# A fused attention, mixer and expert kernel: context parts two groups ahead, left sides on VectorE, expert splits and transpositions reordered

### What is the reference?

```python
def xattn(x, latents, mask, ...):              # x: context, latents: normed tokens
    xn, ln = layernorm(x), layernorm(latents)
    q = ln @ Wq.T
    kv = concatenate([xn @ Wkv.T, ln @ Wlkv.T], axis=1)
    k, v = kv[..., :INNER], kv[..., INNER:]    # 4 heads of 64
    attn = einsum('bhid,bhjd->bhij', rmsnorm(q) * SCALE, rmsnorm(k))
    attn = softmax(where(full_mask, attn, -max))
    return einsum('bhij,bhjd->bhid', attn, v) @ Wo.T + bo

def mixer(x, ...):                             # RWKV6
    delta = shifted - x
    mus = tanh((x + delta * mu0) @ W_x0.T) @ W_x2 + x_bias
    r, k, v, g, w = projections of x + delta * mu_i
    w = -exp(w)
    def step(S, (r_t, k_t, v_t, w_t)):
        kv = k_t[..., :, None] * v_t[..., None, :]
        o_t = einsum('bhk,bhkv->bhv', r_t, S + u * kv)
        return exp(w_t)[..., None] * S + kv, o_t
    o = layernorm_by_head(scan(step)) * gn_weight + gn_bias
    return (o * silu(g)) @ W_o.T

def ffn(x, ...):                               # 16 experts, top 4 in 2 of 4 groups, and a shared one
    inter = silu(x @ gate_proj) * (x @ up_proj)
    return routed_sum(inter @ down_proj) + shared(x)

x = x + xattn(ctx, layernorm(x), mask, ...)
x = x + mixer(layernorm(x), ...)
x = x + ffn(layernorm(x), ...)
```

### Which lines change?

On GpSimd and ScalarE the context parts are made two groups ahead instead of one. The row of deviations is turned and copied at step 3 of an image (counted from 0) instead of at steps 4 and 5, ahead of the latents' output, and the waits on the shared bank follow. The five left sides of the mixer's levels go from GpSimd to VectorE, each ahead of the right sides of its level. The first expert parts on GpSimd go from ahead of the head norm's rates to behind them, between the rates of the expert norm. On TensorE both halves of the gated output are transposed before the first is projected.

```diff
--- before.py
+++ after.py
@@ -477,10 +477,11 @@
             latent_rms(0)
             latent_rms(1)
             split_rest(0)
+            split_rest(1)
             for u in range(groups):
                 b, g = divmod(u, NG)
-                if u + 1 < groups:
-                    split_rest(u + 1)
+                if u + 2 < groups:
+                    split_rest(u + 2)
                 if g == 2 and b + 1 < B:
                     context_scales(b + 1, 1)
                 key_scales(u)
@@ -516,14 +517,6 @@
             pool.memset(rblk[1], 0.0).then_inc(r_zero, 1)
             pool.wait_ge(r_zero, 2)
 
-            pool.wait_ge(kk_evac, 1)
-            for lv in range(1, LEVELS):
-                if lv in (1, 3):
-                    pool.wait_ge(e_act, NT * (lv // 3 + 1))
-                left = lambda v: v.rearrange("p (n s m) -> p n s m", s=2, m=1 << lv)[:, :, 0]
-                pool.tensor_tensor(left(ex[:, lv, :]), left(ex[:, lv, :]), left(rkT), ALU.mult).then_inc(left_ready, 1)
-                pool.wait_ge(left_ready, lv)
-
             pool.wait_ge(dc_evac, 1)
             pool.wait_ge(v_evac, 2)
             pool.wait_ge(tok_T, 3)
@@ -539,17 +532,16 @@
                 pool.wait_ge(ed_high, e + 1)
                 pool.tensor_tensor(down_part[e % 2][1], ed[:, e, :], down_part[e % 2][0].bitcast(F32), ALU.subtract).then_inc(ed_low, 1)
 
-            gate_up_low(0)
-            gate_up_low(1)
-            down_low(0)
-
             for h in range(2):
                 pool.wait_ge(gn_var, h + 1)
                 part = slice(2 * H * h, 2 * H * (h + 1))
                 then(pool.tensor_scalar(hs[:, 2, part], hs[:, 1, part], 1.0 / DH, LN_EPS, ALU.mult, ALU.add))
                 pool.tensor_tensor(hs[:, 2, part], hs[:, 2, part], neg_half[:, 0:2 * H], ALU.pow).then_inc(gn_r, 1)
+            gate_up_low(0)
             rstd(4)
+            gate_up_low(1)
             rstd(5)
+            down_low(0)
             for e in range(NE + 1):
                 if e + 2 < NE + 1:
                     gate_up_low(e + 2)
@@ -625,10 +617,8 @@
                 pe.wait_ge(ctx_ready, 2 * (b + 1))
                 if b == 1:
                     pe.wait_ge(ls_evac, 1)
-                elif b == 2:
-                    pe.wait_ge(mbc_evac, 1)
                 elif b:
-                    pe.wait_ge(olat_evac, b - 2)
+                    pe.wait_ge(mbc_evac, b - 1)
                 to = misc if b else ps[5]
                 nc.tensor.transpose(to[0:FULL + 1, 0:P], csd[:], ident[:]).then_inc(sdT_mm, 1)
 
@@ -724,7 +714,9 @@
 
             def latent_out(b):
 
-                if b + 1 < B:
+                if b + 3 < B:
+                    pe.wait_ge(sdT_evac, b + 4)
+                elif b + 1 < B:
                     pe.wait_ge(mbc_evac, b + 2)
                 else:
                     pe.wait_ge(o_evac, 2 * b)
@@ -736,8 +728,6 @@
 
                 pe.wait_ge(y_evac, b + 1)
                 pe.wait_ge(olat_evac, b + 1)
-                if b + 3 < B:
-                    pe.wait_ge(sdT_evac, b + 4)
                 if b == 5:
                     pe.wait_ge(tok_T_evac, 3)
                 for c in range(2):
@@ -808,8 +798,8 @@
                     project(1, misc[:, D:2 * D])
                 if g == 0 and b == B:
                     project(2, ps[5][:, 0:D])
-                if g == 3 and 2 <= b <= B + 1:
-                    latent_out(b - 2)
+                if g == 3 and b + 1 < B:
+                    turn_sd(b + 1)
                 if g == 5 and 2 <= b <= B + 1:
                     turn_sum(b - 2)
                 if g == 6 and 2 <= b <= B + 1:
@@ -820,8 +810,8 @@
                     turn_max(b - 1)
                 if g == 2 and 1 <= b <= B:
                     spread_max(b - 1)
-                if g == 4 and b + 1 < B:
-                    turn_sd(b + 1)
+                if g == 3 and 2 <= b <= B + 1:
+                    latent_out(b - 2)
                 if g == 4 and b == 7:
                     pe.wait_ge(olat_evac, 6)
                     turn_tokens(0, misc)
@@ -967,9 +957,10 @@
             own_values(1)
             weigh(0)
             weigh(1)
-            for half in range(2):
-                turn_gated(half)
-                project_mixer(half)
+            turn_gated(0)
+            turn_gated(1)
+            project_mixer(0)
+            project_mixer(1)
             pe.wait_ge(v_evac, 2)
             turn_tokens(2, ps[0])
 
@@ -1152,16 +1143,15 @@
             evac_sd(0)
             evac_queries()
             split_high(0)
+            split_high(1)
             for j in range(4):
                 fold_high_part(j)
             for u in range(steps):
                 b, g = divmod(u, NG)
-                if g == 5 and b + 1 < B:
-                    evac_sd(b + 1)
                 if g == 5 and b == 7:
                     evac_tokens(0, misc)
-                if u + 1 < groups:
-                    split_high(u + 1)
+                if u + 2 < groups:
+                    split_high(u + 2)
                 if u < groups:
                     scale_context(u)
                 if 0 <= u - SUM < groups:
@@ -1178,6 +1168,8 @@
                     evac_heads(b - 2)
                 if g == 2 and 1 <= b <= B:
                     evac_max(b - 1)
+                if g == 3 and b + 1 < B:
+                    evac_sd(b + 1)
 
             act.wait_ge(mixer_in, MIXER)
             first_tanh(0)
@@ -1536,6 +1528,13 @@
             dve.wait_ge(kk_evac, 1)
             V.scalar_tensor_tensor(ruk[:], rT[:], bonus[:, 0:1], rkT[:], ALU.mult, ALU.mult).then_inc(ruk_ready, 1)
 
+            def left_side(lv):
+
+                if lv == 3:
+                    dve.wait_ge(e_act, 2 * NT)
+                left = lambda v: v.rearrange("p (n s m) -> p n s m", s=2, m=1 << lv)[:, :, 0]
+                V.tensor_tensor(left(ex[:, lv, :]), left(ex[:, lv, :]), left(rkT), ALU.mult).then_inc(left_ready, 1)
+
             def right_side(lv):
 
                 if lv in (1, 3):
@@ -1592,11 +1591,14 @@
                 dve.wait_ge(res_add, 3 + half)
                 norm_tokens(4 + half, acc, big)
 
+            dve.wait_ge(e_act, NT)
+            left_side(1)
             right_side(1)
             dve.wait_ge(a_zero, 1)
             for lv in range(LEVELS):
                 pick_weights(lv)
                 if lv + 2 < LEVELS:
+                    left_side(lv + 2)
                     right_side(lv + 2)
             variance(0)
             variance(1)
```

### Where does the old version spend its time?

How to read it: one execution, slowest core, us unless ns; L and a number is a source line. 1 busy time by engine, 2 the same in 40 slices (tenths; PEclk the granted TensorE clock), 3 DMA queues, 4 the chain that set the end, 5 groups by cost and what they waited for, 6 DMA issues and landing times.

```text
span 533.8 us, 6522 instructions
## 1 busy us (share of the span) xinstructions
PE 456.2 (85%) x2108; PEld 356.9 (67%) x2108; DVE 371.3 (70%) x850; ACT 217.5 (41%) x471; POOL 269.0 (50%) x261
## 2 busy tenths in 40 slices
PE   3787669889998999989999998885996867879996
PEld 0464446668876878778777787762374746668885
DVE  5746575787887788887876676524679435887676
ACT  0235433535552564545545544321233014344551
POOL 5443866658567468576485563001464120445550
PEclk9999896989996999999999999897999756999999
DMA  8605851051051051501400001910000000000001
GB/s 246 169 1 139 235 138 50 1 137 47 7 135 48 7 132 49 133 6 51 93 2 1 2 1 26 406 71 0 1 0 0 1 0 1 0 2 1 1 1 41
DMA packets 23590, 31.74 MB, mean 59 GB/s; under 512 B 2674, under 2 KB 19268, under 8 KB 23556
## 3 DMA queue, kind: packets, MB, share of 16 engines
q1 hardware_dynamic: 23556, 31.32, 20.8%
HBM read 30.69 MB, written 0.52 MB: 58 GB/s over the span
## 4 chain that ended last, share of the span: by engine, by line
PE 36%; DVE 27%; POOL 22%; issue 9%; ACT 3%; DMA 1%; SPq 0%; DVEq 0%; POOLq 0%; ACTq 0%
PE bank L564 34%; POOL kr L469 14%; DVE kss L1357 5%; DVE arena L1369 4%; DVE arena L1405 4%; POOL split_b L463 3%; POOL crs L440 2%; DVE kguard L1360 2%; DVE arena L1565 1%; DVE big L1287 1%; DVE arena L1551 1%; DMA mask_in<-in_p_mask 1%; DVE st L1277 1%; POOL rs L431 1%; DVE split_b L1622 1%
## 5 line engine op out<-in xcount | busy, mean ns | idle before, releaser
L564 PE MATMUL bank<-keyq,split_b 96*128 96x512 f32 (+2 forms) x828 | 199.0, 391 | 30.0 <-POOL split_b L463 20.9
L564 PEld LDWEIGHTS bank<-keyq,split_b 96*128 96x128 f32 (+2 forms) x828 | 146.4, 195 | 68.9 <-POOL split_b L463 28.9
L469 POOL TENSOR_TENSOR kr<-kguard,neg_half 128x8 f32<-128x8 f32 (+1 forms) x56 | 87.0, 1553 | 97.1 <-DVE kguard L1360 96.7
L564 PE MATMUL bank<-arena 128*128 128x193 f32 (+4 forms) x528 | 103.8, 342 | 9.5 <-ACT arena L1106 4.5
L564 PEld LDWEIGHTS bank<-arena 128*128 128x128 f32 (+2 forms) x528 | 89.4, 198 | 21.2 <-issue 9.4
L1369 DVE TENSOR_TENSOR arena<-bank,kr 128x512 f32<-128x512 f32 (+1 forms) x56 | 36.6, 653 | 52.9 <-POOL kr L469 52.9
L1099 ACT ACTIVATE arena<-bank 128x512 f32<-128x512 f32 (+1 forms) x56 | 31.7, 566 | 98.6 <-PE bank L564 98.5
L463 POOL TENSOR_TENSOR split_b<-arena,split_b 98x512 fp32r<-98x512 f32 (+1 forms) x56 | 65.1, 1162 | 9.7 <-ACT split_b L1082 9.7
L564 PE MATMUL bank<-split_b,keyq 128*128 128x512 f32 x204 | 52.1, 407 | 0.0
L564 PEld LDWEIGHTS bank<-split_b,keyq 128*128 128x128 f32 x204 | 39.3, 199 | 7.9
L1357 DVE TENSOR_REDUCE kss<-arena 128x8 f32<-128x512 f32 (+1 forms) x56 | 35.8, 639 | 10.7 <-ACT arena L1099 10.6
(11 more groups left out here) (214 smaller groups left out, 578.0 us busy)
## 6 DMA issues: line engine op xcount, KB each, us to landing
arena<-in_p_ctxT SPq DMA_DIRECT2D x8, 1200.8 KB, 8.7
arena<-in_ctx SPq DMA_DIRECT2D x16, 576.0 KB, 4.5
arena<-in_p_experts SPq DMA_DIRECT2D x1, 2688.0 KB, 18.2
arena<-in_p_experts SPq DMA_DIRECT2D x1, 2304.0 KB, 11.9
arena<-in_p_experts SPq DMA_DIRECT2D x1, 1536.0 KB, 6.5
X<-in_x SPq DMA_DIRECT2D x1, 512.0 KB, 4.0
arena<-in_t_Wlkv SPq DMA_DIRECT2D x1, 512.0 KB, 8.9
out<-arena SPq DMA_DIRECT2D x4, 128.0 KB, 1.8
```

Source lines behind the costliest of these rows:

```text
L469: pool.tensor_tensor(kr[0:r, n % 2, 0:k], kg_[0:r, n % 2, 0:k], neg_half[0:r, 0:4 * k].rearrange("p (t h) -> p t h", h=H), ALU.pow).then_i ...
L564: return nc.tensor.matmul(out_, l, r, start=start, stop=stop, skip_group_check=shared)
```

### How long did it take before?

| | us |
|---|---|
| median of 3 runs | 533.01 (532.64 to 538.74) |
| profiled execution | 535.57 |
| its span | 533.8 |
| PE, PEld busy | 456.2, 356.9 |
| DVE, POOL, ACT busy | 371.3, 269.0, 217.5 |

### What was expected?

The prediction took TensorE's waits for GpSimd's low parts to bound the attention stage and VectorE's chain the mixer levels. It summed 12 + 0.4 + 2.5 = 15 us saved, so 518 us, range 508 to 529.

### What happened to the run time?

New time over old: 0.9898, so faster.

Over 20 runs each the changed kernel takes 531.28 us (median) and the kernel before 536.84 us; the ratio is 0.9898, with a 95% interval of 0.9875 to 0.992. (The 533.01 us ahead is the median of the first three of those runs.) So the change makes it about 1.0% faster, 5.5 us, where 15 us were forecast; 531.28 us lies above the range given (508 to 529).

The account below looks back on a forecast made before the run.

Parts of the forecast that it names:

- the attention stage: TensorE's waits for GpSimd's low parts, 20.9 us, should mostly go with parts made one group earlier; 12 us counted.
- the next link: At the attention stage's start, without context sums, rates, norm and free score bank would soon hold TensorE; hence 12 of 20.9 us.
- The way to the slower side: ScalarE stands for a late deviations row, up to 3.3 us at seven borders; about 541 us; chance of slower 0.05.
- The mixer's levels: VectorE's chain: moving expert parts away saves 2.5 us once, five left sides cost 2.1 us; net 0.4 us.
- Behind the levels: Both transpositions ahead of the first projection save about 3 us, expert parts between the rates give back 0.5; 2.5 us.

Follow-up runs that it names:

- the attention part alone: The changed kernel with the mixer's edits taken back, context parts and turning of the deviations as changed: 534.81 us against 538.41 us for the kernel before, ratio 0.9926.
- the mixer's part of the change alone: The changed kernel with its attention edits taken back, the mixer as changed: 534.32 us against 538.41 us for the kernel before, ratio 0.9901.

### Why the gain was a third of the forecast

**Main cause.** Of the 15 us forecast, 12 were to come from the attention stage, and about 4 did. The groups of that stage were paced by a round trip of VectorE and GpSimd, not by TensorE's waits. Per group VectorE sums the squares, GpSimd raises to a power for 1.64 us (the key rates), and VectorE stands until it can scale the scores, about 0.9 us each time. From 100 to 300 us VectorE was busy for 157.0 us and waited 32.8 us for these rates and 4.4 us for the squares: 194 of 200 us. Context parts made earlier shorten nothing of that. With the attention part alone the kernel took 534.8 us against 538.4 (ratio 0.9926, 0.989 to 0.9962), about 4 us. With only VectorE's order changed in the kernel before, so that its 0.68-us shift of an older group's scores fills the wait for the rates, and with the context parts left where they were, it took 526.5 us against 538.1 (0.9788, 0.9748 to 0.9828), though TensorE still waited 15.9 us for the low parts.

**The step that failed.** The forecast took TensorE's 20.9 us of waiting for GpSimd's low parts of the context as time to be had, and counted 12 us. The waits went (3.2 us are left), but others took their place: 7.1 us for the turned deviations, 5.5 us for the folded queries, 3.7 us for the exponentials. The sum from 55 to 330 us is 21.7 us, where it was 21.9. From the first to the last key rates the stage became 3.2 us shorter (279.4 to 276.2). The forecast named the next link, rates and norm, but only for the start of the stage; it set the pace from 100 to 300 us too. VectorE's waits in the trace before show it, and so does the chain, which gave the key rates 14% of the span and VectorE 27%, though VectorE seemed only 78% busy from 100 to 300 us.

The Trainium skill, page "Perfetto Trace Analysis", section "Identifying the Most-Contended Engine", says to improve the engine of highest occupancy first, and that TensorE's share of busy matmul time is no good measure of how close a kernel is to its limit. The trace agrees with the second: TensorE's matmuls were busy for 190.3 of 200 us, and yet that engine did not hold the pace. By occupancy VectorE's 157.0 us is the figure to go by, and the trace goes further: 37 us of waiting in the round trip belong to it.

**The new wait is not the cause.** With the deviations turned behind the context sums, TensorE's wait for them fell from 7.1 to 2.7 us and its wait for the exponentials rose from 3.7 to 9.7; the kernel took 530.7 us, where the changed kernel took 530.7 and 531.3 in two measurements. The interval of that run (0.9765 to 0.9913 of the kernel before) is wide, so a gain of one or two us from it stays open.

**The way to the slower side did not come.** ScalarE was feared to stand at the image borders for a late row of deviations; in the trace of the changed kernel it has no idle time ahead of any of its 56 high parts.

**The mixer's levels: right in kind, 0.4 us forecast, 2.85 us measured.** The forecast set 2.5 us, saved once by moving the expert parts away from the right sides, against five left sides of 0.42 us on VectorE. The left sides cost 0.41 to 0.46 us each, as priced, and the right sides that had 4.18 us beside the expert parts take 1.70 alone. The first three intervals between VectorE's picks of weights lose 1.4 us together. The last two lose another 1.5 (6.8 us to 5.4), and that term was not in the sum: it goes with TensorE's granted clock. The rows are the 8 us from the fourth pick (length, busy PE, PEclk), for the kernel before, the changed one, and the kernel before with VectorE's shift moved, whose mixer is the old one:

```profile
413.42:421.42 8.00, 7.88 (x23) 0.61 0.01 2
```

```profile
412.98:420.98 8.00, 6.58 (x35) 1.00 0.01 2
```

```profile
405.52:413.52 8.00, 7.88 (x36) 0.81 0.01 2
```

In those 8 us the clock was below full in all three traces with the old mixer (0.61, 0.61, 0.81) and full in all five with the new one; in the 5.4 us ahead of them TensorE had been busy for 1.97 us in the kernel before and for 3.54 in the changed one. How long it stays down differs: in the last kernel shown it came back sooner, and there the two intervals take 5.3 us with the old order.

**Behind the levels: 2.5 us forecast, 1.65 measured.** The forecast was 3 us from both transpositions ahead of the projections, less 0.5 for the expert parts put between the rates. The second transposition starts at 427.94 instead of 434.36 us, and from the last pick to the first half's norm for the experts it is 16.8 us instead of 19.8: the 3 us came. What the expert parts give back was sized too small: VectorE's norm takes 1.67 and 1.13 us for the two halves with these parts beside it, 0.73 us each before, 1.3 us in all. The mixer from the first pick is worth 4.5 us between the two traces, above the forecast (2.9); but against the old mixer in the trace where the clock came back sooner (44.1 us) it is 2.6, so what it has above the forecast came with the clock, which the forecast did not have: luck.

**What was given back.** Between the last key rates and the first pick, the profiled execution of the changed kernel is 5.0 us longer (32.9 and 39.6 against 29.5 and 38.0). TensorE's granted clock was lower in parts of it: 0.67 in the last 10 us ahead of the residual sum, against 1.00, though in the 10 us before those it was the other way, 1.00 against 0.83. With the mixer's part of the change alone, where the attention stage is the old one, the first of these stretches took 31.8 us, so of its 3.4 us some 2 may be scatter. Eight matmuls of 128x512 of the mixer's start, the kernel before and then the changed one (start, us, engine, line):

```profile
372.98 3.70 PE L564 MATMUL bank<-arena,wx2a 128*128 128x512 f32 x8 [0.73 <-ACT side L1143]
```

```profile
372.13 6.04 PE L556 MATMUL bank<-arena,wx2a 128*128 128x512 f32 x8 [0.73 <-ACT side L1134]
```

The same run of matmuls takes 6.04 us in place of 3.70, at a granted clock of 0.50 (1.2 GHz) up to 375.5 us. The longer start (39.6 to 40.1 us) is found in all five traces with the mixer's edits and in none of the three without them, though the edits come later in the program; no run here tells why, and whether that is more than chance stays open. In the same way the whole change added nothing clear to the kernel with VectorE's shift moved: with and without it the time was 526.5 us (0.9736 and 0.9788 of the kernel before, with overlapping intervals).

### What carries over to other kernels?

When one engine idles for a partner, first ask which engine has no slack at all: add to each engine's busy time the waits that its own order puts into a round trip, and compare with the stretch. A wait on another engine may only change its name when it is removed; here 21.9 us became 21.7. A round trip between two in-order engines is filled by moving a piece of other work of the waiting engine behind its request: here one 0.68-us instruction per group, moved, took off 2.1% by itself, where the whole change took 1.0% (1.5% in a second measurement). And gains need not add up: on top of that move the whole change was worth nothing that the times show clearly.

### What did the runs show of the hardware?

VectorE and GpSimd can slow each other. The running maximum takes 0.69 us when a short low part (0.46 us) has ended before it and 1.03 us when it starts within a full one (1.27 us); four right sides take 1.70 us alone and 3.40 us beside a 1.98-us product on GpSimd. The other way too, but only in one order. In the kernel before with VectorE's shift moved, the key rates of a full group took 2.02 to 2.05 us in the 22 groups in which a shift that started before them was still running. In the 7 groups in which the rates started first they took their 1.64 us, and the shift inside them its 0.68. One of each (start, us):

```profile
207.20 0.69 DVE L1405 TENSOR_TENSOR arena<-arena,side 128x512 f32<-128x512 f32 x1
207.36 2.02 POOL L469 TENSOR_TENSOR kr<-kguard,neg_half 128x8 f32<-128x8 f32 x1 [1.43 <-DVE kguard L1360]
```

```profile
203.06 1.64 POOL L469 TENSOR_TENSOR kr<-kguard,neg_half 128x8 f32<-128x8 f32 x1 [1.42 <-DVE kguard L1360]
203.23 0.68 DVE L1405 TENSOR_TENSOR arena<-arena,side 128x512 f32<-128x512 f32 x1
```

The Trainium skill, page "SBUF — State Buffer", section "SBUF: two separate sides", says that a VectorE operation with two inputs in SBUF and a GpSimd operation that reads SBUF lock a shared pair of ports, so that the second waits for the whole of the first. The trace agrees in kind: the right sides lose 1.70 us beside a GpSimd operation of 1.98. They lose 2.48 us beside 3.57 us of expert parts, so not all of a GpSimd operation's time is lost to VectorE. And the shift that ran its 0.68 us inside the key rates was not slowed at all, so these rates did not hold VectorE up for their whole time.

A pipeline that ends sooner can lose it again behind its end. In the changed kernel with the shift moved, two stretches between the last key rates and the residual sum ran at these granted clocks (busy PE, PEld, DVE, ACT, POOL, then PEclk):

```profile
315.00:335.00 20.00, 12.52 (x52) 9.83 (x51) 9.08 (x21) 4.23 (x8) 1.39 (x1) 0.77 0.88 335
335.00:356.00 21.00, 18.68 (x89) 15.88 (x87) 3.99 (x14) 4.78 (x13) 0.00 (x0) 0.74 0.00 1
```

From the last key rates to the residual sum it took 40.8 us instead of 29.5 before, where the clock was 0.91 from 330 to 350 us and 1.00 from there to the sum. It has TensorE waiting in turn with VectorE and ScalarE, and no run parts these waits from the clock. The granted clock was at 1.00 (2.4 GHz) up to 325 us and at 0.50 (1.2 GHz) from 330 to 335; TensorE had been busy for 3.55 us of 315 to 320 and for 2.61 us of 320 to 325.
